# Local attention layers: division of p in place, rows between the rotations, q and k transposed ahead of the scores

## What was changed

The diagonal matrices go. GpSimd multiplies p in place by the reciprocal sums, and TensorE turns it with a transpose. VectorE makes the normalised rows between the rotation of q and that of k instead of behind both. TensorE transposes q and k behind the v projection, next to the scores, instead of first in the round. ScalarE takes gelu and the copy of v ahead of the copies of q and k, and the second half of the exponentials ahead of the copy of the attention's output.

```diff
--- before.py
+++ after.py
@@ -541,7 +541,6 @@
         vv = [rb(f"b_v{i}", [P, H1, DH1]) for i in range(RV)]
         va = [rb(f"b_va{i}", [P, H1, DH1]) for i in range(RV)]
         pp = [[rb(f"b_p{hp}{i}", [P, H1 // 2, SPAN]) for i in range(2)] for hp in range(2)]
-        dg = [[rb(f"b_dg{hp}{i}", [P, H1 // 2, P]) for i in range(2)] for hp in range(2)]
         pT = [[rb(f"b_pT{hp}{i}", [P, H1 // 2, P]) for i in range(2)] for hp in range(2)]
         mxl = [rb(f"b_mx{i}", [P, H1]) for i in range(2)]
         rdl = [rb(f"b_rd{i}", [P, H1]) for i in range(2)]
@@ -580,7 +579,7 @@
         b_vc, b_clip, b_ssq, b_sum = sem("b_vc"), sem("b_clip"), sem("b_ssq"), sem("b_sum")
         b_rn, b_kn, b_qTT, b_kTT = sem("b_rn"), sem("b_kn"), sem("b_qTT"), sem("b_kTT")
         b_qTc, b_kTc, b_s, b_max, b_exp = sem("b_qTc"), sem("b_kTc"), sem("b_s"), sem("b_max"), sem("b_exp")
-        b_rden, b_diag = sem("b_rden"), [sem(f"b_diag{hp}") for hp in range(2)]
+        b_rden, b_div = sem("b_rden"), [sem(f"b_div{hp}") for hp in range(2)]
         b_pT, b_pTd = [sem(f"b_pT{hp}") for hp in range(2)], [sem(f"b_pTd{hp}") for hp in range(2)]
         b_o, b_oTc, b_wo, b_res, b_keep, b_zero = (sem("b_o"), sem("b_oTc"), sem("b_wo"), sem("b_res"),
                                                    sem("b_keep"), sem("b_zero"))
@@ -667,11 +666,10 @@
 
             def turn_p(n):
                 for hp in range(2):
-                    pe.wait_ge(b_diag[hp], n + 1)
+                    pe.wait_ge(b_div[hp], n + 1)
                     pe.wait_ge((f_gelu, f_u)[hp], max(n - 1, 0))
                     for p in range(H1 // 2):
-                        done = mm(bank[5 + hp][:, p * P:(p + 1) * P], pp[hp][n % 2][:, p, :], dg[hp][n % 2][:, p, :],
-                                  start=True, stop=True)
+                        done = tr(bank[5 + hp][:, p * P:(p + 1) * P], pp[hp][n % 2][:, p, :], ident[:, :])
                     done.then_inc(b_pT[hp], 1)
 
             def values(n):
@@ -723,15 +721,15 @@
 
             pe.wait_ge(a_dve, A_OVER)
             for r in range(N + 7):
-                if 0 <= r - 3 < N:
-                    turn_q(r - 3)
-                    turn_k(r - 3)
                 if 0 <= r - 5 < N:
                     out_proj(r - 5)
                 if 0 <= r - 6 < N:
                     up_proj(r - 6)
                 if 0 <= r - 1 < N:
                     project_v(r - 1)
+                if 0 <= r - 3 < N:
+                    turn_q(r - 3)
+                    turn_k(r - 3)
                 if 0 <= r - 3 < N:
                     scores(r - 3)
                 if 0 <= r - 6 < N:
@@ -776,6 +774,13 @@
                 return done
 
             for r in range(N + 7):
+                if 0 <= r - 6 < N:
+                    gelu(r - 6)
+                n = r - 1
+                if 0 <= n < N:
+                    ac.wait_ge(b_v, n + 1)
+                    ac.wait_ge(b_o, max(n - RV + 1, 0))
+                    act.copy(vv[n % RV][:, :, :].rearrange("p h d -> p (h d)"), bank[4]).then_inc(b_vc, 1)
                 n = r - 3
                 if 0 <= n < N:
                     j = TILES[n][2]
@@ -785,13 +790,6 @@
                     ac.wait_ge(b_zero, 1)
                     act.copy(kT[n // TPB % 2][:, :, WIN + j * P:WIN + (j + 1) * P],
                              bank[3].rearrange("p (c t) -> p c t", t=P)).then_inc(b_kTc, 1)
-                if 0 <= r - 6 < N:
-                    gelu(r - 6)
-                n = r - 1
-                if 0 <= n < N:
-                    ac.wait_ge(b_v, n + 1)
-                    ac.wait_ge(b_o, max(n - RV + 1, 0))
-                    act.copy(vv[n % RV][:, :, :].rearrange("p h d -> p (h d)"), bank[4]).then_inc(b_vc, 1)
                 n = r - 3
                 if 0 <= n < N:
                     ac.wait_ge(b_max, n + 1)
@@ -806,13 +804,13 @@
                     ac.wait_ge(b_zero, 1)
                     act.copy(hTa[b][0:half, j * P:(j + 1) * P], bank[7][0:half, 0:P])
                     act.copy(hTa[b][half:P, j * P + 1:(j + 1) * P + 1], bank[7][half:P, 0:P]).then_inc(b_h, 1)
+                n = r - 3
+                if 0 <= n < N:
+                    attend(n, 1).then_inc(b_exp, 1)
                 n = r - 4
                 if 0 <= n < N:
                     ac.wait_ge(b_o, n + 1)
                     act.copy(ooT[n % 2][:, :, :].rearrange("p c t -> p (c t)"), bank[4]).then_inc(b_oTc, 1)
-                n = r - 3
-                if 0 <= n < N:
-                    attend(n, 1).then_inc(b_exp, 1)
 
 
         def vector_b(dv):
@@ -920,12 +918,12 @@
                     spread(hS[n % RH][:, :], stat[n % 4], f_eps)
                 if 0 <= r - 1 < N:
                     rotate(r - 1, 0)
+                n = r - 5
+                if 0 <= n < N:
+                    dv.wait_ge(f_rstd, n + 1)
+                    normal(nn[n % 2][:, :], hS[n % RH][:, :], stat[n % 4]).then_inc(f_n, 1)
                 if 0 <= r - 1 < N:
                     rotate(r - 1, 1)
-                n = r - 5
-                if 0 <= n < N:
-                    dv.wait_ge(f_rstd, n + 1)
-                    normal(nn[n % 2][:, :], hS[n % RH][:, :], stat[n % 4]).then_inc(f_n, 1)
                 n = r - 5
                 if 0 <= n < N:
                     b, l, j, t = tile(n)
@@ -975,13 +973,11 @@
                 gp.wait_ge(ready, count)
                 gps.tensor_tensor(st[:, 8:9], st[:, 9:10], minus_half[:, 0:1], ALU.pow).then_inc(done, 1)
 
-            def diagonal(n, hp):
+            def divide(n, hp):
                 gp.wait_ge(b_rden, n + 1)
-                gp.wait_ge(b_pT[hp], max(n - 1, 0))
-                wide = [P, H1 // 2, P]
-                gps.tensor_tensor(dg[hp][n % 2][:, :, :], ident[:, :].unsqueeze(1).to_broadcast(wide),
-                                  rdl[n % 2][:, 4 * hp:4 * hp + 4].unsqueeze(2).to_broadcast(wide),
-                                  ALU.mult).then_inc(b_diag[hp], 1)
+                gps.tensor_tensor(pp[hp][n % 2][:, :, :], pp[hp][n % 2][:, :, :],
+                                  rdl[n % 2][:, 4 * hp:4 * hp + 4].unsqueeze(2).to_broadcast([P, H1 // 2, P]),
+                                  ALU.mult).then_inc(b_div[hp], 1)
 
             for r in range(N + 8):
                 if r < N:
@@ -990,8 +986,8 @@
                         gp.wait_ge(a_ln, t + 1)
                         gps.tensor_copy(xin[:, t, :], x[:, t, :]).then_inc(b_keep, 1)
                 if 0 <= r - 4 < N:
-                    diagonal(r - 4, 0)
-                    diagonal(r - 4, 1)
+                    divide(r - 4, 0)
+                    divide(r - 4, 1)
                 n = r - 2
                 if 0 <= n < N:
                     gp.wait_ge(b_clip, n + 1)
```

More of the change, by code:

```diff
@@ L922, in vector_b @@
                     rotate(r - 1, 0)
-                if 0 <= r - 1 < N:
-                    rotate(r - 1, 1)
                 n = r - 5
@@ L928, in vector_b @@
                     normal(nn[n % 2][:, :], hS[n % RH][:, :], stat[n % 4]).then_inc(f_n, 1)
+                if 0 <= r - 1 < N:
+                    rotate(r - 1, 1)
                 n = r - 5
```

## The program it belongs to

```python
def _layer(x, wqkv, qs, ksc, wo, lg, lb, w1, b1, w2, b2):
    h = shift_token(x)                       # second half of the features comes from the row before
    q, k, v = jnp.split(h @ wqkv, 3, axis=-1)
    q, k, v = (to_heads(q), to_heads(k), to_heads(v))      # 8 heads of 64
    q = l2norm(q) * qs
    k = l2norm(k) * ksc
    q, k = rotary_xpos(q, k)
    o = local_attention(q, k, v)             # blocks of 64; each sees itself and the block before; softmax
    x = x + o.transpose(0, 2, 1, 3).reshape(b, n, INNER) @ wo
    h = shift_token(x)
    h = (h - mu) / jnp.sqrt(var + 1e-05) * lg + lb
    a, g = jnp.split(h @ w1 + b1, 2, axis=-1)
    return x + (a * jax.nn.gelu(g, approximate=False)) @ w2 + b2
```

## The kernel as it stood

| what | value |
|---|---|
| median of 3 runs | 1370.92 us |
| the profiled execution: its time, its span | 1372.01 us, 1370.2 us |
| busy over the span: PE, DVE, ACT, POOL | 87%, 61%, 60%, 30% |
| mean granted TensorE clock | 0.967 |
| first and last b_ss power on POOL (32 tiles) | 500.1 and 891.9 us |
| exponentials, ACT L773, mean of one | 458 ns |
| building of one half of the diagonals, POOL L982, mean | 1041 ns |
| scaling of k, POOL L1002, mean | 1044 ns |

### One profiled run, no edit

The page is one execution under the profiler, slowest core; times in us unless marked ns, Lnnn a source line. Parts: engine busy times, 40 slices in busy tenths (PEclk is TensorE's granted clock), DMA queues, the critical chain, the costliest instruction groups (busy, mean ns, idle before and its releaser), DMA issues.

```text
span 1370.2 us, 22799 instructions
## 1 busy us (share of the span) xinstructions
PE 1195.6 (87%) x8528; PEld 818.6 (60%) x8528; DVE 836.2 (61%) x1870; ACT 826.9 (60%) x1841; POOL 411.3 (30%) x391
## 2 busy tenths in 40 slices
PE   5999999999999968889889889876676689889997
PEld 3455555455555336667667667664455467778996
DVE  4867667787677357777888777854565534323213
ACT  2577776767767746888888888852232255424332
POOL 2310010111100047777687777632212000000001
PEclk8999999999999999999999999996899899999999
DMA  5300000000000011011011011004000000000000
GB/s 157 94 16 1 17 0 16 17 1 16 1 16 1 0 31 28 18 29 30 17 30 31 18 29 30 17 8 121 23 16 0 1 1 1 1 0 1 17 1 16
DMA packets 33501, 29.82 MB, mean 22 GB/s; under 512 B 15172, under 2 KB 26224, under 8 KB 33008
## 3 DMA queue, kind: packets, MB, share of 16 engines
q1 hardware_dynamic: 32960, 27.78, 8.0%
q10 hardware_dynamic: 432, 0.59, 0.1%
HBM read 13.15 MB, written 1.05 MB: 10 GB/s over the span
## 4 chain that ended last, share of the span: by engine, by line
PE 52%; POOL 21%; DVE 11%; issue 9%; ACT 6%; DMA 1%; SPq 0%; POOLq 0%; ACTq 0%; DVEq 0%
PE psum L252 9%; PE psum L227 9%; PE psum L1162 8%; PE psum L236 7%; POOL b_ss L998 6%; POOL b_r L1016 5%; POOL b_dg L982 4%; DVE a_mx L394 3%; POOL b_r L1002 2%; PE psum L1150 2%; PE psum L276 2%; PE psum L1152 2%; PE psum L1151 2%; ACT c_p L1280 2%; PE psum L1221 2%
## 5 line engine op out<-in xcount | busy, mean ns | idle before, releaser
L394 DVE TENSOR_REDUCE a_mx<-psum 128x1 f32<-128x1024 f32 x256 | 304.7, 1221 | 111.5 <-PE psum L252 111.3
L342 ACT ACTIVATE a_p<-psum 128x512 f32<-128x512 f32 x512 | 269.8, 602 | 117.5 <-PE psum L236 116.6
L252 PE MATMUL psum<-a_alone,a_q 128*128 128x512 f32 x512 | 220.1, 437 | 13.2 <-DVE a_mx L394 7.8
L236 PE MATMUL psum<-a_shifted,a_alone 128*128 128x512 f32 x512 | 200.4, 397 | 1.8 <-ACT a_p L342 1.8
L252 PEld LDWEIGHTS psum<-a_alone,a_q 128*128 128x128 f32 x512 | 95.4, 189 | 141.0 <-DVE a_mx L394 81.6
L773 ACT ACTIVATE b_p<-psum,b_mx,b_ss 128x128 f32<-128x128 f32 x256 | 114.1, 458 | 43.1 <-DVE b_mx L902 43.0
L1267 ACT ACTIVATE d_h<-psum 128x512 f32<-128x512 f32 x128 | 74.1, 598 | 105.2 <-PE psum L1152 101.1
L227 PE MATMUL psum<-a_p,a_v 128*9 128x512 f32 x1024 | 133.8, 595 | 2.6 <-ACT a_oT L371 2.6
L1162 PE MATMUL psum<-d_pj,d_h 128*128 128x128 f32 x1024 | 120.7, 276 | 8.3 <-ACT d_h L1267 8.3
L1162 PEld LDWEIGHTS psum<-d_pj,d_h 128*128 128x128 f32 x1024 | 117.9, 192 | 12.1 <-ACT d_h L1267 10.8
L236 PEld LDWEIGHTS psum<-a_shifted,a_alone 128*128 128x128 f32 x512 | 95.6, 188 | 30.9 <-ACT a_p L342 16.3
(11 more groups left out here) (195 smaller groups left out, 2294.5 us busy)
## 6 DMA issues: line engine op xcount, KB each, us to landing
b_va<-b_v SPq DMA_DIRECT2D x60, 128.0 KB, 2.3
a_alone<-a_k SPq DMA_DIRECT2D x32, 128.0 KB, 2.4
b_rot<-in_c_rot SPq DMA_DIRECT2D x2, 1024.0 KB, 6.8
d_fc_in<-in_fc_w SPq DMA_DIRECT2D x8, 256.0 KB, 2.7
d_pj<-in_proj_w SPq DMA_DIRECT2D x8, 256.0 KB, 5.2
b_wqkv<-in_wqkv SPq DMA_DIRECT2D x2, 768.0 KB
x<-in_x SPq DMA_DIRECT2D x4, 256.0 KB, 4.6
f_h<-x SPq DMA_DIRECT2D x32, 32.0 KB
```

Of the source, the lines that this page charges most:

```text
L236: mm(out, alone[u // 2 % 2][:, hh, kt * P:(kt + 1) * P], shifted[u % 2][:, :], start=True, stop=True).then_inc(a_soon, 1)
L252: done = mm(out[i], qrows[G % 3][:, q0:q0 + P], alone[G % 2][:, hh, i * BANK:(i + 1) * BANK], start=True, stop=True)
L342: act.activation(probs[t % PROBS][:, :], out, ACTF.Exp, scale=1.0 / float(DH0) ** 0.5).then_inc(a_act, 1)
L394: vec.reduce_max(mx[u % 2][:, qt, hh:hh + 1], psum[:, 2 * (k % 2):2 * (k % 2) + 2, :].rearrange("p a k -> p (a k)"), AXX).then_inc(a_dve, 1)
```

## Timing with the edit

The edit cost 2.2% of the run time.

The changed kernel takes 1400.95 us (median of 4 runs, 1398.98 to 1405.3) against 1371.04 us for the kernel before in the same runs: a ratio of 1.0222, 95% interval 1.0195 to 1.025, so it is about 30 us slower. The profiled execution took 1400.04 us with a span of 1398.1 us and a mean granted TensorE clock of 0.960.

The account below looks back on a forecast made before the run. No engine is full; a ring of waits sets the local layers' round of 12.84 us. It grows by 1.0 to 1.3 us, over 32 tiles 32 to 42 us: 1408 us, 1384 to 1426 in 8 of 10 cases.

Parts of the forecast that it names:

- The leg behind the output projection: Output, up and v projections take 3.26 us, then three copies of 0.59 each; scores start near 712.35 instead of 711.04.
- The leg ahead of it: First exponential to output projection: the projection starts about as before, 707.3 instead of 707.45, behind second exponentials and b_oT copy.
- the second term: ScalarE's waits that the shorter turn of p ends: 0.1 to 0.3 us taken off a round.
- The early rows are not used: TensorE has the normalised rows over a microsecond earlier, but the output projection still waits for the b_oT copy, until 707.3.
- The way to the other side: ScalarE reaches the b_oT copy early enough: 0.6 us a round gained, 1351 us; faster by over 0.2% had chance 0.13.
- The division in place: On GpSimd, dividing p costs about what building the diagonals did.
- the ring: Waits setting a round: second exponentials, b_oT copy, projections, three copies, scores; 1.0 to 1.3 us longer than 12.84.

## Afterwards

### Why the prediction was right, and which of its terms were off

The forecast was slower, 1408 us with a range of 1384 to 1426; the kernel took 1400.95 us. The cause was the forecast one, but that the sum came so near is in part luck, because two errors went opposite ways: a regular round, one at full clock, grew by 0.62 us where 1.0 to 1.3 were forecast, and a lower clock, which was not forecast, added 11.4 us.

The main cause: with q and k transposed behind the v projection and copied behind the copy of v, three copies on ScalarE stand between the v projection and the scores. In a regular round the scores then start 5.05 us behind the output projection instead of 3.59. With this move alone undone, on both engines, and the rest of the change kept the kernel took 1355.57 us, faster than the 1369.36 us of the kernel before beside it; with this move alone added to the kernel before it took 1419.93 us.

- **The leg behind the output projection.** The forecast put the scores at 712.35 where the projection starts at 707.3, about 5.05 us apart, by adding three copies of 0.59 us to the 3.26 us of the projections. Measured: 5.05 us. The copies overlap (they start 0.48 us apart), and 0.08 us more ahead of the first copy and 0.15 us behind the last make up for it.
- **The leg ahead of it: the term that was too small.** The leg runs from the first exponential to the output projection, 6.55 us before. The forecast took 0.15 us off it for the exchange of the second exponentials and the copy of the attention's output on ScalarE, and 0.1 to 0.3 us for waits of ScalarE that the shorter turn of p ends; a round was to grow by 1.0 to 1.3 us (by its own terms 1.0 to 1.2). The leg shrank by 0.82 us, so the second term was 0.67 us, and a regular round grew by 0.62 (13.46 instead of 12.84). The second half of the exponentials starts 704.08 - 700.80 = 3.28 us behind the first, where the copy that had its place started 4.01 us behind (704.91 - 700.90). The plain transposes of p take 1.04 us instead of 1.95, so the projections of q and k come sooner behind them; the squares, which waited for these, run back to back and start 1.76 instead of 1.96 us behind the first exponential, and the wait of 0.18 us for the weighting of v is gone. The turn of p was said to relieve TensorE where ScalarE sets the pace; but ScalarE waits for that very TensorE work. Two runs bear this out: the copy of the attention's output starts 713.73 - 709.70 = 4.03 us behind the first exponential in the kernel with the move of q and k alone, which keeps the diagonals, and 705.06 - 701.78 = 3.28 in the changed kernel with this copy back ahead of the second exponentials. (The two also differ in where VectorE makes the normalised rows, but ScalarE waits for VectorE nowhere between these two starts.) The squares of the kernel before, in its timeline:

```profile
702.86 0.60 ACT L768 ACTIVATE b_sq<-psum 128x512 f32<-128x512 f32 x1
...
703.71 0.60 ACT L768 ACTIVATE b_sq<-psum 128x512 f32<-128x512 f32 x1 [0.26 <-PE psum L630]
```

- **The clock, not foreseen.** TensorE's granted clock fell to half in some rounds, which took up to 16.38 us. With products that nothing reads put into TensorE's waits it stayed at 1.00 once the pipeline was full and the kernel took 1389.28 us; in the local layers that is 11.4 us off a loss of 28.3. The other 16.9 us, by which this kernel's local layers are still longer than before, are 21.0 us more in 28 rounds (379.44 against 358.48), of which 28 times 0.62 us makes 17.4, less 4.0 us in the first three rounds, while the pipeline fills (29.26 against 33.29).
- **The early rows are not used: right.** TensorE turns them 704.86 - 700.80 = 4.06 us behind the first exponential instead of 5.51 (706.41 - 700.90), and then waits 1.34 us. But the forecast took the copy of the attention's output for the only thing in the way, and it was not: the rows, turned and then scaled by VectorE behind the second rotation, are ready at 706.39, and the copy ends at 706.43. With that copy back ahead of the exponentials the kernel took 1396.84 us, no measurable gain.
- **The way to the other side.** The forecast saw a faster kernel, 1351 us, if ScalarE reached the copy of the attention's output early enough. With that copy early the kernel took 1396.84 us, so that condition was not enough; what turned the sign was the order of q and k.
- **The division in place: right.** A half of it takes 1.04 us on GpSimd, as the building of a half of the diagonals did. How the 14 us that the kernel gains without the move of q and k divide between the rows, the shorter turn of p and ScalarE's order was not tried apart.

### What to carry to other kernels

Where engines with fixed lists hand work to each other in a ring, lay the new order out as legs between two marks and ask for each leg what stands in it: an operation that is free beside another engine's work costs its full length when it is moved next to its reader, and here three copies in a row did. When two waits end within 0.1 us of each other, moving one gains nothing until the other moves as well. And longer waits of TensorE can be paid for twice, the second time at a lower clock: the changed kernel had such rounds, and so had the kernel before with the move of q and k alone, without the shorter turn of p; the kernel with the shorter turn and q and k first had none once the pipeline was full. So count the granted clock of each round, not only its mean.

### What the runs showed of the hardware

The granted clock fell in stretches in which no single wait of TensorE was longer than 1.34 us. TensorE's timeline of the changed kernel around such a fall:

```profile
784.33 0.29 PE L684 MATMUL psum<-b_pT,b_v 128*64 128x64 f32 x4
785.86 0.33 PE L700 MATMUL psum<-ident,f_n 128*128 128x128 f32 x1 [1.23 <-DVE f_n L855]
787.53 2.05 PE L693 MATMUL psum<-b_wo,b_oT 128*128 128x128 f32 x8 [1.34 <-ACT b_oT L813]
789.37 2.77 PE L709 MATMUL psum<-f_nT,b_w 128*114 128x128 f32 x12
791.93 1.83 PE L615 MATMUL psum<-b_wqkv,b_hTa 128*128 128x512 f32 x2
...
803.92 2.04 PE L693 MATMUL psum<-b_wo,b_oT 128*128 128x128 f32 x8 [1.34 <-ACT b_oT L813]
```

The windows of 2 us of the same stretch (the clock is the third number from the end):

```profile
784.00:786.00 2.00, 0.77 (x23) 0.62 (x19) 1.81 (x5) 1.96 (x9) 0.77 (x2) 1.00 0.03 8
786.00:788.00 2.00, 0.66 (x3) 0.50 (x3) 2.00 (x6) 1.98 (x7) 1.79 (x2) 0.68 0.00 0
788.00:790.00 2.00, 2.00 (x11) 2.00 (x11) 1.13 (x4) 0.72 (x1) 0.41 (x1) 0.50 0.00 0
...
794.00:796.00 2.00, 1.51 (x25) 1.08 (x28) 0.00 (x0) 1.98 (x4) 1.92 (x2) 1.00 0.20 47
```

Between 784.6 and 787.5 TensorE did one product of 0.33 us; the clock then went to 0.50, which is 1.2 of 2.4 GHz, and the output projection took 2.05 us where it takes 1.13 at 1.00, the up projection 2.77 instead of 1.47, the v projection 1.83 instead of 1.02. All of these stand on the ring, so nearly the whole difference, 3.03 us, is added to the round: the next output projection starts 803.92 - 787.53 = 16.39 us behind this one, 2.93 more than in a regular round. It is slow again (2.04 us), behind waits of the regular lengths, 0.99 and 1.34 us. These two waits stand in the regular rounds too, and the clock fell in some of the rounds alone; in the kernel before TensorE waited 1.54 us for the rows in each round and the clock stayed at 1.00 from 533.4 us on. What decides between the rounds stays open. With seven idle products in these waits, and in the kernel with q and k first again, the clock fell in no round once the pipeline was full.

The Trainium skill, TensorE: Matmul & The Clock Gate, Part 1, says that the clock has two levels, half and full, and is set by how busy TensorE has been recently. The trace agrees: 0.50 and 1.00, in the windows shown with a value between only where the clock changed, and idle products, which leave the rest of the work as it is, kept it at 1.00.
